# A sandwich of attention and feed-forward over eight cores: four places for normalized token tiles, two for staged ones, and a finer wait ahead of the first scores

**Profiler page.** How to read it: one execution, slowest core, us unless ns; L and a number is a source line. 1 busy time by engine, 2 the same in 40 slices (tenths; PEclk the granted TensorE clock), 3 DMA queues, 4 the chain that set the end, 5 groups by cost and what they waited for, 6 DMA issues and landing times.

```text
span 1655.1 us, 39312 instructions; the slowest of 8 cores (1644.1 to 1655.1 us)
## 1 busy us (share of the span) xinstructions
PE 1537.3 (93%) x13316; PEld 1235.0 (75%) x13316; DVE 783.0 (47%) x1636; ACT 675.4 (41%) x1540; POOL 87.0 (5%) x162
## 2 busy tenths in 40 slices
PE   5787798899999999999999999999999999999984
PEld 2676676677788788888887878887888888888852
DVE  2577455526463544626354434535352625352533
ACT  1465534334344353434443433443443433343322
POOL 4110000000000000000000000000000000000000
PEclk9998787999999999999999999999999999999987
DMA  9996457355756484854955944983782476266410
GB/s 176 267 260 141 114 147 198 150 144 178 206 191 205 150 278 144 257 180 157 265 179 209 292 150 157 292 265 115 242 300 72 179 268 246 73 243 243 190 52 26
DMA packets 73534, 314.55 MB, mean 190 GB/s; under 512 B 8847, under 2 KB 8975, under 8 KB 50816
## 3 DMA queue, kind: packets, MB, share of 16 engines
q1 hardware_dynamic: 47840, 233.85, 42.9%
q0 software_dynamic: 25504, 78.19, 17.8%
HBM read 262.78 MB, written 58.20 MB: 194 GB/s over the span
## 4 chain that ended last, share of the span: by engine, by line
PE 82%; DMA 5%; DVE 4%; ACT 3%; issue 2%; DVEq 1%; ACTq 1%; POOL 1%; SPq 0%; POOLq 0%
PE psO L1383 26%; PE psS L1360 25%; PE psE L1527 6%; PE psE L1410 6%; PE psE L1467 6%; PE psE L1336 6%; DMA s_rb<-rb 2%; DMA vscr<-s_xk 2%; DVE s_rinv L1095 1%; PE psE L1308 1%; DMA s_xs<-xkv 1%; PE psE L1538 1%; PE psE L1496 1%; PE psE L1480 1%; DVEq L1038 1%
## 5 line engine op out<-in xcount | busy, mean ns | idle before, releaser
L1360 PE MATMUL psS<-s_qp,s_ktile 128*128 128x256 bf16 (+1 forms) x4352 | 557.4, 273 | 19.3 <-ACT s_qp L820 11.1
L1383 PE MATMUL psO<-s_ptb,s_vtile 128*128 128x256 bf16 (+1 forms) x4352 | 560.7, 273 | 7.0 <-DVE s_ptb L1068 7.0
L1360 PEld LDWEIGHTS psS<-s_qp,s_ktile 128*128 128x128 bf16 x4352 | 415.6, 99 | 98.4 <-issue 25.7
L1383 PEld LDWEIGHTS psO<-s_ptb,s_vtile 128*128 128x128 bf16 x4352 | 421.3, 99 | 59.5 <-issue 8.1
L830 ACT ACTIVATE s_ptb<-psS,s_cst 128x256 bf16<-128x256 f32 (+1 forms) x544 | 252.9, 467 | 351.3 <-PE psS L1360 334.5
L1088 DVE TENSOR_TENSOR s_acc<-s_acc,s_ptb 128x256 f32<-128x256 f32 (+1 forms) x528 | 220.3, 417 | 243.0 <-ACT s_ptb L830 197.4
L1527 PE MATMUL psE<-s_bw,s_xnT 128*128 128x512 bf16 x488 | 117.0, 383 | 1.6 <-ACT s_xnT L918 1.5
L1134 DVE SCALAR_TENSOR_TENSOR s_av<-psE,s_sc_a,s_cbc 128x512 f32<-128x512 f32 x60 | 45.1, 751 | 153.3 <-PE psE L1467 153.1
L1467 PE MATMUL psE<-s_wfc,s_hT 128*128 128x512 bf16 x480 | 114.9, 383 | 2.1 <-DVE s_cbc L1022 2.1
L1410 PE MATMUL psE<-s_yb,s_wv 128*128 128x256 bf16 x960 | 116.1, 275 | 0.0
L1410 PEld LDWEIGHTS psE<-s_yb,s_wv 128*128 128x128 bf16 x960 | 94.6, 99 | 11.6
(11 more groups left out here) (194 smaller groups left out, 1193.3 us busy)
## 6 DMA issues: line engine op xcount, KB each, us to landing
s_ktile<-kscr SPq DMA_DIRECT2D x84, 1024.0 KB, 6.7
s_vtile<-vscr SPq DMA_DIRECT2D x84, 1024.0 KB, 9.4
s_xs<-xkv POOLq DMA_DIRECT2D x53, 512.0 KB, 9.1
s_xb<-xq POOLq DMA_DIRECT2D x32, 512.0 KB, 8.3
out<-s_xb POOLq DMA_DIRECT2D x32, 512.0 KB, 4.9
vscr<-s_xk SPq DMA_DIRECT2D x48, 256.0 KB, 8.1
kscr<-s_ks SPq DMA_DIRECT2D x48, 256.0 KB, 6.9
yscr<-s_xh SPq DMA_DIRECT2D x15, 512.0 KB, 2.6
```

The costliest lines, as they stand in the source:

```text
L1360: mm = e.matmul(out=bank_of(b)[:, lo:256], lhsT=ktile[:, ko:ko + 128], rhs=qp[:, qo + lo:qo + GQ], start=c == 0, stop=c == NCH - 1)
L1383: mm = e.matmul(out=psO[:, c * GQ + lo:(c + 1) * GQ], lhsT=vtile[:, vo:vo + 128], rhs=pt_ap(m, lo), start=ms == 0 and c % 2 == 0, stop=las ...
```

**Starting point.**

| what | before |
|---|---|
| median of 3 runs | 1652.29 us |
| profiled execution, own time | 1656.69 us |
| its span, slowest core (core 3) | 1655.1 us |
| spans of the 8 cores | 1644.1 to 1655.1 us |
| mean granted TensorE clock, by core | 0.964 to 0.981 |
| PE / DVE / ACT busy (core 3) | 1537.3 / 783.0 / 675.4 us |
| PE busy in 150 to 215 us, granted clock | 52.0 us of 65, 0.76 |
| PE busy in 215 to 345 us, granted clock | 112.2 us of 130, 0.84 |
| PE busy in 430 to 1280 us, granted clock | 837.3 us of 850, 1.00 |

**Task.**

```python
# x: (4, 8192, 1024) float32
def layer(x):
    x = x + layernorm(attn(layernorm(x)))
    return x + layernorm(ffn(layernorm(x)))

def attn(x):                      # one head, causal, 1024 wide
    q, k, v = x @ Wq, x @ Wk, x @ Wv
    att = softmax(causal(q @ k.T / 32))
    return layer_norm(att @ v + v) @ Wfc + bfc

def ffn(x):                       # base + shared low rank + top 2 of 6 low-rank experts
    return x @ base_W.T + base_b + (x @ shared_A.T) @ shared_B.T + routed(x)
```

**Patch.** The ring of normalized tiles `xk` has four places in place of two, with a store semaphore for each: `pb` of a tile now waits for the store and the transposes of the tile four before it. The staging buffer `xs` has two slots in place of three from group 4 on, and seven in place of eight before. The first scores of a group no longer wait, ahead of the first matmul, for query chunks 4 to 7; each pair of chunks is waited for at the matmul that reads it first.

```diff
-XS = 3
-XEARLY = 8
+XS = 2
+XEARLY = 7
+XR = 4
...
-        xk = sb("xk", [128, 2 * D], BF16)
+        xk = sb("xk", [128, XR * D], BF16)
...
-        vst_out = [sem(f"vst_out{b}") for b in range(2)]
+        vst_out = [sem(f"vst_out{b}") for b in range(XR)]
...
-            return xk[:, (t % 2) * D:(t % 2 + 1) * D]
+            return xk[:, (t % XR) * D:(t % XR + 1) * D]
...
-                                    in_=xk[:, ring]).then_inc(
-                                        vst_out[ms % 2], 16)
+                                    in_=xh_tile(ms)).then_inc(
+                                        vst_out[ms % XR], 16)
...
-                        if ms >= 4 * NDIR + 2:
-
-                            e.wait_ge(vst_out[ms % 2],
-                                      16 * ((ms - 4 * NDIR) // 2))
-                            t2 = ("pt", 0, ms - 2)
+                        if ms >= 4 * NDIR + XR:
+
+                            e.wait_ge(vst_out[ms % XR],
+                                      16 * ((ms - 4 * NDIR) // XR))
+                            t2 = ("pt", 0, ms - XR)
...
-                        if ms == 0:
-
-                            for j in range(2, 4):
-                                b2 = eb(("q", g, j))[1]
-                                e.wait_ge(free[b2], after(("q", g, j), b2))
                         claim(tag, b)
                         for c in range(NCH):
+                            if ms == 0 and c % 2 == 0:
+
+                                t2 = ("q", g, c // 2)
+                                b2 = eb(t2)[1]
+                                e.wait_ge(free[b2], after(t2, b2))
```

More of the change, by code:

```diff
@@ L652, in _ @@
                             else:
-                                nst = 16 * 2 * (kb + 1 - NDIR)
+                                nst = 16 * (kb + 1 - NDIR)
                                 for b in range(2):
-                                    e.wait_ge(kst_out[b], nst)
-                                    e.wait_ge(vst_out[b], nst)
+                                    e.wait_ge(kst_out[b], 2 * nst)
+                                for b in range(XR):
+                                    e.wait_ge(vst_out[b], 4 // XR * nst)
                         if s not in seen:
@@ L669, in _ @@
                     e.wait_ge(kst_out[b], 16 * 2 * (NKV - NDIR))
-                    e.wait_ge(vst_out[b], 16 * 2 * (NKV - NDIR))
+                for b in range(XR):
+                    e.wait_ge(vst_out[b], 16 * 4 // XR * (NKV - NDIR))
             @block.gpsimd
```

**Estimate beforehand.** The prediction took TensorE as the bound, stopping only where an engine that feeds it is late. It summed 36 us lost to staging, less 14 us (ring) and 6 us (finer wait), to 16 us slower: 1668 us, range 1638 to 1700.

**Effect.** Change in run time: +7.7%.

| what | before | after |
|---|---|---|
| median | 1652.55 us (4 runs) | 1783.7 us (4 runs) |
| ratio, 95% interval | | 1.0774 [1.0747, 1.08] |
| profiled execution, own time | 1656.69 us | 1784.18 us |
| its span, slowest core | 1655.1 us (core 3) | 1782.7 us (core 7) |
| mean granted TensorE clock, by core | 0.964 to 0.981 | 0.934 to 0.955 |

The changed kernel is slower by 7.7%, about 128 us. Some executions of these kernels, one of the four of the changed kernel among them, fall in a slower state, in which the cores of one die show a lower clock and the time is longer, and ratios are taken from the others alone. First the page of the kernel after: busy time of TensorE, its busy tenths and granted clock over 40 slices of the span, and the shares of the chain of waits that ended last.

What follows compares the result with a forecast made beforehand.

Steps and rivals of the forecast that it cites:

- The mechanism and the count: From group 4 on, VectorE stands still for a slot's whole load behind `pb`: 24 stalls of some 7 us, 168 us.
- the share that shows: TensorE's epilogue turns, every 3.5 us, hide part of each VectorE stall; 1.5 us shows, 24 times, 36 us lost.
- The finer wait: Before a group's first scores, six of eight matmuls can start while the last query chunk is evicted: 6 us gained.
- The ring's 14 us: Four places for normalized tiles end waits for stores; of TensorE's 23.4 us waiting for tiles, 14 us gained.
- The way out that the prediction named for bursts: VectorE stalls falling on several entries in a row would show in full and lead past 1690 us.

**Why the prediction was wrong.**

The main cause: with two staging slots, the load of a tile is released by the instruction that stands directly ahead of its reader in VectorE's order, so VectorE stands still until the load has landed, 24 times and 205.0 us in all on the slowest core. The two staging constants changed alone make the kernel 1.0763 times as long, [1.0735, 1.0791], and the whole change 1.0774, [1.0747, 1.08]; with two slots kept and the order altered so that work lies between release and reader, the waits fell to 26.4 us and the ratio to 0.986.

- **The mechanism and the count were right.** The prediction read from the order that two tiles in each of nine groups and six in group 4 would meet the wait; the trace has 24. It put one at 7 us from a load timed before; they took 8.5 us on average (205.0 / 24).
- **The step that failed is the share that shows.** The prediction let epilogue turns, which come 3.5 us apart, hide most of a stall two turns long, so that 1.5 us of 7 would show and 36 us in all. On the slowest core groups 4 to 13 grew by 139.4 us, which is 5.8 us for each stall of 8.5. TensorE walks the same fixed order: in the stall at 425 us it had 3.6 us of work, about one turn, left before the consumer of VectorE's next result, and then stood for 10.06 us, as long as VectorE itself, since VectorE came back with arrears. How much shows hangs on where the stall falls: the longest, 15.64 us near 1300 us, did not stop TensorE. The kernel before had a sign of the size: VectorE's longest wait for a store, 9.42 us, stopped TensorE for 7.5 us.
- **The clock was left out of the sum.** TensorE's busy time for the same matmuls in groups 4 to 13 rose by 43.0 us (1.8 us a stall) beside 96.4 us more idle time (4.0 a stall). The granted clock of group 6 went from 0.98 to 0.84, that of group 8 from 1.00 to 0.97. With the order altered and most of the stalls gone, the mean clock of the cores was 0.979 to 0.983, against 0.934 to 0.955 in the changed kernel. A stall that stops TensorE is thus paid twice, while it lasts and for some microseconds behind it.
- **The finer wait was sized well.** 6 us were forecast; the finer wait alone gave a ratio of 0.997, [0.9956, 0.9984], about 5 us, with the wait for evicted query chunks down from 11.1 us to 2.1.
- **The ring's 14 us did not come as time.** TensorE's waits for normalized tiles did fall by about that much (24.6 to 9.7 us) with the ring and the finer wait in place and three staging slots, yet the ratio was 0.9985, [0.9971, 0.9999], no better than the finer wait alone. ScalarE then waited up to 13.62 us for a place in the two-place buffer of transposed tiles, and TensorE 12.21 us behind it. That run also had the scratch of GpSimd's DMA descriptors halved, to make room; what this adds is open. With two slots the ring and the finer wait together left no mark on the time: 1.0774 with them, 1.0763 without.
- **The staging's own gain was put at nothing.** Up to the end of group 3 the changed kernel is ahead by 11.3 us on the slowest core and by 8.8 us in the mean of the cores, and the two staging constants alone give 8.3 of these 8.8 us. ScalarE's waits for stores of transposed tiles, 9.0 to 11.0 us a core at that place before, are all but gone there. The prediction had no term for this; by which way the constants do it, no run shows.
- **The way out that the prediction named for bursts was too narrow.** It gave past 1690 us if stalls fell on several entries in a row. But from group 7 on, where each group has two stalls 15 to 30 us apart, the stretches grew by 80.7 us as well, 5.8 us for each of 14 stalls.

What stays open is how the 1.4% gained with the altered order is shared out. A lead of some 9 us, against 24 us in all, is there by the end of group 3, as in the changed kernel, and goes with the staging; how much of the rest belongs to the distance of the loads and how much to the other spacing of the stages was not tried apart.

**What to carry to other kernels.**

Count the lead of a load not in slots but in instructions of the engine that reads it: from the instruction that frees the slot to the one that reads the new data. Taking a slot away shortens that distance by one whole period, and where it reaches zero the engine waits for each such load, whatever its share of busy time says (VectorE was 47% busy here). Where engines walk one fixed order, do not count on the fed engine to hide most of a stall: here, of 8.5 us, 4.0 showed as idle time and 1.8 more as slower clock on average, and single stalls cost from nothing to their full length. The trace of an existing stall of that engine is the best guide. The Trainium skill (Trainium Kernel Development and Optimization, Best Practices) says "Double-buffer for performance: Overlap DMA with compute". Two buffers did so here only with the order changed, at 26.4 us of waits; in the old order they left 205.0. And before a deeper ring is credited with a wait that it ends, look for the next ring in the same path: with three slots it was here the one of transposed tiles, behind which the wait came back.

**What was not expected of the hardware.**

TensorE's clock followed its stops closely. Ahead of the 10.06 us stop in group 6 eight matmuls of 256 columns took 1.04 us; behind it they took 1.91 us and, 6.2 us after the restart, 1.04 us again; after the next stop, 8.90 us long, 1.87 us. The starts of neighbouring groups of eight lie 1.71 us and 0.87 us apart, the engine's two levels, 1.2 and 2.4 GHz. The Trainium skill (TensorE: Matmul & The Clock Gate, What's actually happening) has an idle and a busy state with these two clocks, and the trace agrees by that factor of 1.97. Over groups 4 to 13 TensorE's busy time for the same matmuls grew by 43.0 us, about a third of the loss, which no row of waits shows: it stands only in the busy time and in the granted clock.
